# Branch order, input order, casting weight DMAs and clearing of keys in an attention and gated-FFN kernel

**Profiler page.** The page is one execution under the profiler, slowest core; times in us unless marked ns, Lnnn a source line. Parts: engine busy times, 40 slices in busy tenths (PEclk is TensorE's granted clock), DMA queues, the critical chain, the costliest instruction groups (busy, mean ns, idle before and its releaser), DMA issues.

```text
span 180.3 us, 2860 instructions; the slowest of 8 cores (177.6 to 180.3 us)
## 1 busy us (share of the span) xinstructions
PE 153.4 (85%) x902; PEld 106.6 (59%) x902; DVE 128.8 (71%) x471; ACT 115.5 (64%) x227; POOL 74.8 (42%) x110
## 2 busy tenths in 40 slices
PE   3828969968998999999899887299999998999960
PEld 3714846457864577666666454165558876778850
DVE  3593779894978979797975979205966963937874
ACT  4209568956489787778677657056646469883830
POOL 8455950866762141414115681241655255020202
PEclk9985987985599999999999999659999999999998
DMA  4997000211011020202011000000000000000012
GB/s 123 213 307 246 0 2 0 62 33 29 0 32 26 5 58 4 58 0 58 0 33 33 0 4 0 7 0 0 0 0 4 0 0 0 0 2 4 27 31 58
DMA packets 4944, 6.57 MB, mean 36 GB/s; under 512 B 832, under 2 KB 3520, under 8 KB 4928
## 3 DMA queue, kind: packets, MB, share of 16 engines
q1 hardware_dynamic: 4496, 5.91, 12.0%
q10 hardware_dynamic: 432, 0.46, 0.9%
HBM read 4.01 MB, written 0.52 MB: 25 GB/s over the span
## 4 chain that ended last, share of the span: by engine, by line
PE 53%; ACT 15%; DVE 14%; issue 9%; POOL 5%; DMA 3%; POOLq 1%; DVEq 0%; ACTq 0%
PE banks L576 10%; PE banks L592 9%; PE banks L611 9%; PE banks L643 7%; PE banks L644 6%; PE banks L496 4%; DVE banks L1116 3%; PE banks L518 3%; DMA x_sb<-x 3%; DVE xn L1045 2%; PE banks L498 2%; PE banks L490 2%; POOL rstd L377 2%; DVE work L1173 2%; ACT work L845 2%
## 5 line engine op out<-in xcount | busy, mean ns | idle before, releaser
L1116 DVE CUSTOM_DVE_ANT_0 banks<-banks,later 128x128 f32<-128x128 f32 (+3 forms) x128 | 59.6, 517 | 11.4 <-PE banks L576 11.3
L813 ACT ACTIVATE probs<-banks 128x512 f32<-128x512 f32 (+1 forms) x88 | 46.3, 561 | 16.9 <-PE banks L592 16.8
L576 PE MATMUL banks<-alone_all,qT_all 128*128 128x512 f32 (+1 forms) x88 | 40.4, 469 | 3.5 <-DVE rowmax L1116 1.7
L592 PE MATMUL banks<-qT_exp,alone_all 128*128 128x128 f32 (+3 forms) x128 | 37.3, 355 | 4.6 <-issue 4.4
L444 POOL TENSOR_SCALAR_AFFINE_SELECT probs<-probs 128x512 f32<-128x512 f32 x32 | 20.3, 638 | 49.6 <-ACT probs L813 49.6
L576 PEld LDWEIGHTS banks<-alone_all,qT_all 128*128 128x128 f32 x88 | 17.9, 206 | 20.4 <-DVE rowmax L1116 12.5
L592 PEld LDWEIGHTS banks<-qT_exp,alone_all 128*128 128x128 f32 x128 | 25.0, 214 | 8.3 <-issue 6.1
L611 PE MATMUL banks<-probs,v_sb 128*32 128x128 f32 (+3 forms) x256 | 22.9, 453 | 0.9 <-POOL probs L444 0.5
L377 POOL TENSOR_TENSOR rstd<-veps,neg_half 128x4 f32<-128x4 f32 x8 | 8.5, 1061 | 26.9 <-DVE veps L1038 26.9
L1116 DVE DVE_READ_ACCUMULATOR2_ANT rowmax<- 128x1 f32 x128 | 18.0, 141 | 0.0
L644 PE MATMUL banks<-alone_all,w_hi 128*128 128x512 f32 (+1 forms) x48 | 16.4, 357 | 0.0
(11 more groups left out here) (127 smaller groups left out, 267.8 us busy)
## 6 DMA issues: line engine op xcount, KB each, us to landing
ffn_f<-ffn_w SPq DMA_DIRECT2D x4, 704.0 KB, 12.6
alone_all<-kT_flat SPq DMA_DIRECT2D x28, 64.0 KB, 2.0
x_sb<-x SPq DMA_DIRECT2D x2, 256.0 KB, 6.4
out<-x_sb SPq DMA_DIRECT2D x4, 128.0 KB, 1.9
wqkv<-qkv_w ACTq DMA_DIRECT2D x1, 192.0 KB, 4.3
qkvb<-qkv_b ACTq DMA_DIRECT2D x1, 192.0 KB, 6.7
ropes<-rope ACTq DMA_DIRECT2D x1, 64.0 KB, 10.2
wproj<-proj_w SPq DMA_DIRECT2D x1, 64.0 KB, 11.1
```

Source lines behind the costliest of these rows:

```text
L576: nc.tensor.matmul(banks[:, BANK_S + n % SRING, 0:len(heads) * nk], qT_max[:, u % 2, qt * P:nk], kT[:, u % KRING, heads[0]:heads[-1] + 1, ...
L592: last = nc.tensor.matmul(banks[:, BANK_E + n % ERING, i * nq:(i + 1) * nq], kT[:, u % KRING, head, kt * P:(kt + 1) * P], qT_exp[:, u % 2, ...
L813: nc.scalar.activation(probs[:, kt, heads[0]:heads[-1] + 1, 0:nq], banks[:, BANK_E + n % ERING, 0:len(heads) * nq].rearrange("p (h n) -> p ...
L1116: last = nc.vector.tensor_tensor_reduce(score, score, later[:, (TILES - 1 - qt) * P:], 1.0, MASKED, ALU.add, ALU.max, rowmax[:, b, qt, hea ...
```

**Starting point.**

| | us |
|---|---|
| median of 3 runs | 181.88 (181.54 to 182.2) |
| profiled execution, its own time | 182.01 |
| profiled execution, span of the slowest core | 180.3 |
| busy: TensorE 153.4, VectorE 128.8, ScalarE 115.5, GpSimd 74.8 | |

**Reference program.**

```python
def reference(x, ...):            # x: 16 x 512 x 128, float32
    x = x + layernorm(attn(layernorm(x)))     # 16 heads of 8, rope, causal softmax, projection
    x = x + layernorm(ffn(layernorm(x)))
    return x
# ffn: h = silu(tlin(x, w1)) * tlin(x, w2)     128 -> 512
#      h = gelu(tlin(h, h1)); h = gelu(tlin(h, h2))   512 -> 512, exact gelu
#      return tlin(h, w3)                       512 -> 128
# tlin(x, w, s) = (x @ w.T) * s, with w of -1, 0 and 1
```

**Modification.**

- TensorE's branch tests for no low bits first, so that the path taken here is emitted directly behind the test.
- x and the output lie in memory by partition row (the host reorders them). The first batch of x comes in two halves, one on SyncE's queue and one at the head of ScalarE's; the second batch is issued when the first has landed, and the FFN weights after it. The rotation table goes ahead of the bias.
- w_hi is no longer copied by ScalarE: GpSimd issues four DMAs in steps 6 to 9 that read the weights again and cast them. All eight sums of low bits move into the steps on ScalarE, four of them to where copies were.
- The clearing of the second and third key buffers moves from GpSimd to ScalarE, ahead of its first emptying of a bank.
- The filling transposes become 28 and 48 instead of 24 and 32, with 10 more directly before the steps.

```diff
-HIGH_STEPS = (1, 2, 3, 5)
-LOW_SUMS = (6, 7, 9, 10)
+HIGH_STEPS = (6, 7, 8, 9)
+LOW_SUMS = (1, 2, 3, 5, 6, 7, 9, 10)
-WARM = {"xn0": 24, "q0": 32}
+WARM = {"xn0": 28, "q0": 48}
+WARM_LAST = 10
 # SyncE
-            sp.dma_start(x_sb[:, 0], x_tiles[0]).then_inc(x_in_sem[0], 16)
-            sp.dma_start(x_sb[:, 1], x_tiles[1]).then_inc(x_in_sem[1], 16)
+            half = TILES // 2
+            sp.dma_start(x_sb[:, 0, 0:half], x_in[0][:, 0:half]).then_inc(x_in_sem[0], 16)
+            sp.wait_ge(x_in_sem[0], 16 * 2)
+            sp.dma_start(x_sb[:, 1], x_in[1]).then_inc(x_in_sem[1], 16)
-                sp.dma_start(out_tiles[b][:, tiles], x_sb[:, b, tiles]).then_inc(out_stored, 16)
+                sp.dma_start(out[b][:, tiles], x_sb[:, b, tiles]).then_inc(out_stored, 16)
 # GpSimd
-            nc.gpsimd.memset(alone_all[:, PER * TOKENS:].bitcast(F32), 0.0).then_inc(alone_cleared, 1)
+            def weights_high(n):
+                piece = slice(n * W_CUT, (n + 1) * W_CUT)
+                pool.wait_ge(w_in[n], 16)
+                pool.dma_start(w_hi[:, piece], ffn_w[:, piece]).then_inc(w_hi_in[n], 16)
             for s in range(END):
+                if s in HIGH_STEPS:
+                    weights_high(HIGH_STEPS.index(s))
 # TensorE
+            keep_warm(WARM_LAST)
             for s in range(MAIN_STEPS):
                 step(s)
             pe.wait_ge(flag_made, 1)
-            pe.wait_ge(w_hi_ready, 2 * W_PIECES)
+            for n in range(W_PIECES):
+                pe.wait_ge(w_hi_in[n], 16)
             has_low = pe.value_load(flag[0:1, 0:1], min_val=0, max_val=1)
-            with pe.If(has_low != 0):
+            with pe.If(has_low == 0):
+                last_part(False)
+            with pe.Else():
                 last_part(True)
-            with pe.Else():
-                last_part(False)
 # ScalarE
-            def weights_high(n):
-                half = slice(n * W_CUT // 2, (n + 1) * W_CUT // 2)
-                act.wait_ge(w_in[n // 2], 16)
-                nc.scalar.activation(w_hi[:, half], ffn_f32[:, half], ACT.Copy).then_inc(w_hi_ready, 1)
-            for dst, src in ((wqkv[:], qkv_w), (qkvb[:], qkv_b), (ropes[:].rearrange("p t c -> p (t c)"), rope)):
+            half = TILES // 2
+            act.dma_start(x_sb[:, 0, half:], x_in[0][:, half:]).then_inc(x_in_sem[0], 16)
+            for dst, src in ((wqkv[:], qkv_w), (ropes[:].rearrange("p t c -> p (t c)"), rope), (qkvb[:], qkv_b)):
                 act.dma_start(dst, src).then_inc(consts_in, 16)
+            nc.scalar.activation(alone_all[:, PER * TOKENS:],
+                                 later[:, 0:1].to_broadcast([P, (KRING - 1) * PER * TOKENS]), ACT.Copy).then_inc(alone_cleared, 1)
             leave("xn0")
-            for n in range(2 * W_PIECES - len(HIGH_STEPS)):
-                weights_high(n)
-            for n in range(2 * W_PIECES - len(LOW_SUMS)):
-                sum_low(n)
-                if s in HIGH_STEPS:
-                    weights_high(2 * W_PIECES - len(HIGH_STEPS) + HIGH_STEPS.index(s))
 # VectorE
-            dve.wait_ge(x_in_sem[0], 16)
+            dve.wait_ge(x_in_sem[0], 16 * 2)
```

More of the change, by code:

```diff
@@ L150, in build @@
 def build(nc, x_in, qkv_w, proj_w, qkv_b, proj_b, ffn_w, ffn_s, rope, out):
-    x_tiles = x_in.rearrange("b (t p) d -> b p t d", p=P)
-    out_tiles = out.rearrange("b (t p) d -> b p t d", p=P)
     ctx = ExitStack()
@@ L280, in build @@
         x1_ready = sem("x1_ready")
-        w_hi_ready = sem("w_hi_ready")
+        w_hi_in = [sem(f"w_hi_in{n}") for n in range(W_PIECES)]
         lo_summed = sem("lo_summed")
@@ L350, in _ @@
                                  kT_flat[r, :].bitcast(F32)).then_inc(alone_in[u % KRING], 16)
-            half = TILES // 2
             for n in range(2 * BATCHES):
@@ L1398 @@
     x = np.asarray(L0_attn_x)
-    shards = [np.ascontiguousarray(x[c * BATCHES:(c + 1) * BATCHES]) for c in range(CORES)]
+    by_row = x.reshape(ALL_BATCHES, TILES, P, D).transpose(0, 2, 1, 3)
+    shards = [np.ascontiguousarray(by_row[c * BATCHES:(c + 1) * BATCHES]) for c in range(CORES)]
     nc = bacc.Bacc("TRN2", target_bir_lowering=False, num_devices=1)
@@ L1404, in given @@
         return nc.dram_tensor(name, a.shape, mybir.dt.from_np(a.dtype), kind="ExternalInput").ap()
-    out = nc.dram_tensor("out", (BATCHES, TOKENS, D), F32, kind="ExternalOutput").ap()
+    out = nc.dram_tensor("out", (BATCHES, P, TILES, D), F32, kind="ExternalOutput").ap()
     build(nc, given("x", shards[0]), *[given(n, a) for n, a in shared.items()], out)
     r = run_bass_kernel_spmd(nc, [{"x": shard, **shared} for shard in shards], core_ids=list(range(CORES)))
-    return np.concatenate([r.results[c]["out"] for c in range(CORES)], axis=0)
+    rows_out = np.concatenate([r.results[c]["out"] for c in range(CORES)], axis=0)
+    return np.ascontiguousarray(rows_out.transpose(0, 2, 1, 3).reshape(ALL_BATCHES, TOKENS, D))
```

**Effect.** The edit saved 3.1% of the run time.

The changed kernel takes 176.34 us (median of 4 runs, 175.64 to 176.41) against 181.86 us (181.54 to 182.2): ratio 0.9688, 95% interval 0.9657 to 0.9718. It is faster by 5.5 us. The profiled execution took 176.35 us, and its slowest core, core 3, has a span of 174.5 us. (A correction to the text ahead of the prediction: a unit has 11 steps, not 12.)

What follows compares the result with a forecast made beforehand. Until about 26 us the prediction saw one chain, not a full engine, as the bound; later, TensorE's idle at the branch. Its sum, 3.4 - 0.4 + 4 = 7 us gained, gave 174.9 us, range 171.3 to 178.5.

Steps and rivals of the forecast that it cites:

- The rows of xn: Before the steps: four rows without GpSimd's clear take 1.1 us, not 4.19; 3.1 us gained, x in halves perhaps 1 more.
- ScalarE as the next bound: Before the steps: ScalarE's clear, 3.8 us, delays emptying the transposes; xnT at 10.7 us instead of 14.1, 3.4 us gained.
- Clock and filling: Before the steps: projections at full clock take about 1.9 us; 48 filling transposes instead of 32 take back 1.8 us.
- The sums on ScalarE: ScalarE's early steps: sums of 0.77 us instead of weight copies of 0.68; 0.4 us lost.
- The branch, inside: TensorE at the branch: idle from 4.35 to some 1.5 us, no fall of the clock; 4 us reach the end.
- the mechanism that was put aside: Second unit: key copies queue about 6 us behind casting DMAs, branch keeps 4.35 us; about 185 us; chance of slower 0.06.

**Why the prediction was right, and where its sum was not.**

Predicted were 174.9 us (171.3 to 178.5) and a gain of 7 us; measured were 176.34 us and 5.5. The two main causes are as forecast, and each is shown by putting one part back alone. With the branch in its old order the changed kernel took 179.97 us, 3.6 us more; with the keys cleared on GpSimd again it took 179.77 us, 3.4 us more. Together they are worth more than the whole gain, and a third part gives about 4 us back: with the four casting DMAs spread over later steps, instead of issued in one burst, the time is 172.06 us. No run puts the order of the input, or the weight copies on ScalarE, back alone.

- **The rows of xn.** The prediction read from one trace that four rows took 4.19 us beside GpSimd's clear and should take 1.1 alone. They took 1.11, and 4.20 with the clear back. The first batch of x, in two halves on two queues, landed 1.3 us sooner on core 3 (first use at 3.98 us instead of 5.26), for which 1 us was allowed. The Trainium skill, "SBUF — State Buffer", section "Who interferes with whom", says that tensor_scalar can enter a mode with two ports in which VectorE and GpSimd exclude each other, and that the later one waits in full. The trace agrees with the waiting: before, the first of the four rows alone took 3.62 us beside a clear of 3.54 us, and the shortest row 0.33. No row of the trace shows the mode.
- **ScalarE as the next bound.** ScalarE now clears the keys before it can empty the transposed rows (xnT). The clear was estimated at 3.8 us and xnT at 10.7 us; the clear took 3.60 and xnT was there at 10.1. The steps then began 3.4 to 5.3 us sooner by core (25.0 to 27.0 us before, 21.6 on every core after), where the sum had 3.4.
- **Clock and filling.** The projections were to win 1.9 us at full clock and won 1.8: from xnT to the last emptied projection 5.75 us before (14.10 to 19.85, core 0) and 3.99 after (10.10 to 14.09, core 3), at a granted clock of 0.54 and 1.00. The 1.8 us charged for the longer filling was too much: the first queries were ready at 17.55 us and their transposes started at 18.43, 0.9 us late. With the old filling put back alone the steps began 0.6 us sooner on six cores, but the granted clock was 0.57 to 0.76 from 21 to 28 us (on core 3 0.51 from 22 to 28), and the time did not move (176.11 us).
- **The sums on ScalarE.** In the early steps ScalarE was to make sums in place of shorter weight copies. A loss of 0.4 us was charged, and whether there is one is not shown: on core 3 the first unit took 8.2 us instead of 8.6, but at a granted clock of 1.00 instead of 0.80.
- **The branch, inside.** The prediction left 1.5 us of the 4.35 us for which TensorE stood still at the test, and counted a gain of 4 us. The idle fell to 0.77 us, the clock stayed at 1.00, and from the last maximum scores to the first gate core 3 took 8.9 us instead of 14.1: 5.2 us.
- **The branch, at the end: the term that was missing.** The path taken now lies in front of the other, so TensorE has to jump over that one when it is done. The trace shows two packets of instructions in the last 8.5 us, and 3.5 us instead of 1.9 from the issue of the last output store to the end of the span. With no branch in the program this was 1.9 us and the time 173.97. So 1.6 us of the jump came back, and the net worth was 3.6, close to the 4 that were counted with another sum. SyncE waited 3.1 us at the end for the last store to land, instead of 1.5 without the branch, and for TensorE only 0.2: by the times it was the fetch of instructions that held up the store, which no run tests by itself. The Trainium skill, "Runtime: NRT & Kernel Launch", section "Instruction fetch mechanics", says that a taken branch whose target lies outside the fetched window forces a DMA fetch before execution goes on. The trace agrees: with the far jump at the test TensorE stood still for 4.0 to 4.5 us, with the near path for 0.77.
- **The casting DMAs: the mechanism that was put aside.** The prediction named the collision with the key copies as the way to be slower, and left it out of the sum. It happened, to the third unit instead of the second: a key copy took 8.61 us to land instead of 2.0, TensorE waited 4.2 us for it on the slowest core, and in the next 6.5 us it ran at a granted clock of 0.56. The gain of 4.0 us at the front was 1.3 at the last maximum scores. Spread out, the same DMAs cost the copies nothing to speak of (2.7 us at most), and the time fell by 4.3 us (3.7 by the ratios). The kernel before was itself slow here, which the prediction didn't count: its core 3 took 12.4 us from the second unit's first scores to the third's, at a clock of 0.66 and without a late copy. With the DMAs spread five cores take 9.4 us at 1.00, and the slowest still takes 12.3 us at 0.66.

So the direction was right for the reasons given, and the time came out near partly by luck. The front and the inside of the branch gave more than the 7 us of the sum (4.0 and 5.2 on core 3), and two losses that no row of the sum held, about 2.7 us behind the burst and 1.6 at the end, took it below.

**What to carry to other kernels.**

Here a far branch was paid once on either side: put the usual path behind the test, and then look for the jump over the other one. Behind the last matmul it was not free here, as its fetch fell beside the last store; it belongs where nothing is still under way, or out of the program. A transfer moved off an engine isn't free because its own deadline is far: find the small copies with near deadlines that move at the same time, and spread it between them. And price a mechanism that you can name as a term of the sum with a size, not only as a chance.

**What had not been expected of the hardware.**

The clock granted to TensorE differs by core where the work is the same. With the casting DMAs spread, all cores start their second unit at 29.8 to 29.9 us, but between 34 and 38 us three of the eight get 0.50 to 0.57 and the others 1.00. Core 0, then core 4, of that run:

```profile
34.00:38.00 4.00, 2.68 (x20) 2.40 (x20) 3.04 (x12) 2.83 (x6) 2.37 (x5) 1.00 0.36 75
38.00:44.00 6.00, 5.73 (x46) 3.47 (x46) 5.51 (x25) 4.35 (x10) 5.76 (x12) 1.00 0.41 119
```

```profile
34.00:38.00 4.00, 3.82 (x17) 3.48 (x16) 3.09 (x11) 2.07 (x4) 1.66 (x4) 0.50 0.29 68
38.00:44.00 6.00, 4.95 (x17) 3.98 (x15) 3.58 (x13) 3.05 (x6) 4.73 (x10) 0.50 0.45 122
```

Core 0 has done 66 matmuls when core 4 has done 34. The five undisturbed cores end at 167.2 to 167.9 us, the three others at 168.6 to 170.7, and the slowest of them sets the time. In the stretch before, 28 to 34 us, TensorE is busy for 4.5 of 6 us on both kinds of core, so what tips the three is not shown.
